# A recurrent graph layer in blocks of eight nodes: three rows' shares summed on GpSimd instead of VectorE

## The diff under test

At the nodes k = 5, 6, 7 of a block and k = 0, 1 of the next one, the shares in the last three rows of that next block are left out of VectorE's multiply and add. GpSimd multiplies them (3 rows, 192 elements) and adds them to a sum of its own, `late`, and after the fifth node adds that sum to `xpb` once. The far loads, and the load and store of the diagonal, are placed between these sums. The first block's own shares stay with VectorE.

```diff
--- before.py
+++ after.py
@@ -234,7 +234,7 @@
         fresh = sb("fresh", [P, 2, T])
         t1, p1 = fresh[:, 0, :], fresh[:, 1, :]
         wide = sb("wide", [P, 2 * BLK + 1, T])
-        p2, p2_far = wide[:, 0:BLK + 1, :], wide[:, BLK + 1:2 * BLK + 1, :]
+        p2, p2_far, late, late_p = wide[:, 0:6, :], wide[:, 6:11, :], wide[:, 11:14, :], wide[:, 14:17, :]
 
         h8 = slots1[:, :, :, :]
         cnt_of = [BLK - 1 - k + (BLK if k >= BLK - LAG else 0) for k in range(BLK)]
@@ -261,6 +261,26 @@
         def mults(n):
 
             return sum(1 for i in range(n + 1) if wide_rows(i) > 0)
+
+        LATE_K = (BLK - 3, BLK - 2, BLK - 1, 0, 1)
+        LATE_ROWS = 3
+
+        def late_rows(n):
+
+            return n % BLK in LATE_K and BLK - LAG <= n < N - LAG
+
+        def late_block(n):
+
+            return (n + LAG) // BLK
+
+        def late_steps(n, summed):
+
+            j = LATE_K.index(n % BLK)
+            return 10 * (late_block(n) - 1) + (2 * j + 1 if summed else max(2 * j, 1))
+
+        def vector_rows(n):
+
+            return wide_rows(n) - (LATE_ROWS if late_rows(n) else 0)
 
         def state_and_next(n):
 
@@ -271,7 +291,7 @@
         s_r2, s_z2, s_omz, s_hc = sem("r2_ready"), sem("z2_ready"), sem("omz2_ready"), sem("hc_ready")
         s_rx, s_zx, s_cc = sem("rx_ready"), sem("zx_ready"), sem("c_terms_ready")
         s_xa, s_p1, s_t1, s_h = sem("xp_known_part"), sem("p1_ready"), sem("t1_ready"), sem("h_and_next_xp_ready")
-        s_p2, s_wide = sem("p2_ready"), sem("wide_added")
+        s_p2, s_wide, s_late = sem("p2_ready"), sem("wide_added"), sem("late_rows_steps")
         s_cf = [sem(f"coef_row{k}") for k in range(BLK)]
         s_ctp, s_cts, s_cst = sem("coef_turned"), sem("coef_copied"), sem("coef_stored")
         s_band = sem("coef_band_loaded")
@@ -355,7 +375,7 @@
         ae_ld = [sem(f"adj_eps_in{i}") for i in range(HALF)]
         ac_ld = [sem(f"adj_conv_in{i}") for i in range(HALF)]
         o_st = [sem(f"o_st{i}") for i in range(HALF)]
-        s_diag_in, s_diag_eps, s_diag_out = sem("diagonal_loaded"), sem("diagonal_plus_eps"), sem("diagonal_stored")
+        s_diag_in, s_diag_out = sem("diagonal_loaded"), sem("diagonal_stored")
         q_x2, q_ht = sem("x2_ready"), sem("first_states_turned")
         q_st = [sem(f"q_st{i}") for i in range(3)]
         q_mv = [sem(f"q_mv{i}") for i in range(3)]
@@ -513,6 +533,8 @@
                     n = m * BLK + k
                     if m < NBLK - 1:
                         sp.wait_ge(s_p2, mults(n))
+                        if late_rows(n):
+                            sp.wait_ge(s_late, late_steps(n, False))
                         if (m + 1) * BLK + k < N - 1:
                             load_coef_row(m + 1, k)
                     if k == BLK - LAG:
@@ -630,23 +652,60 @@
             load_far(0, 1, s_far[0])
             load_far(0, 2, s_far[0])
             load_far(1, 2, s_far[0])
-
-            g.dma_start(diag[:, :].rearrange("t (n a) -> t n a", a=1), bass.AP(adj.tensor, 0, [[N * N, T], [N + 1, N], [1, 1]]),
-                        allow_slow_non_contiguous=True).then_inc(s_diag_in, 16)
-            pool.wait_ge(s_wload3, 16 * NW3)
-            pool.wait_ge(s_diag_in, 16)
-            g.tensor_scalar(diag[:, :], diag[:, :], eps1[0:T, 0:1], 1.0, ALU.add, ALU.add).then_inc(s_diag_eps, 1)
-            pool.wait_ge(s_diag_eps, 1)
-            for u in range(UN):
-                pool.wait_ge(at_out[u], 32 * (T // UN))
-            g.dma_start(bass.AP(ae_scr.tensor, 0, [[N * N, T], [N + 1, N], [1, 1]]), diag[:, :].rearrange("t (n a) -> t n a", a=1),
-                        allow_slow_non_contiguous=True).then_inc(s_diag_out, 16)
-            pool.wait_ge(s_job_read, 4)
-            load_far(0, 3, s_far[0])
-            pool.wait_ge(s_job_read, 8)
-            load_far(1, 3, s_far[0])
-            pool.wait_ge(s_job_read, 12)
-            load_far(2, 3, s_far[1])
+            def add_late(n):
+
+                m, k, block_ = n // BLK, n % BLK, late_block(n)
+                to = block_ * BLK + BLK - LATE_ROWS
+                first_share = k == LATE_K[0]
+                o = (cf_first[k] + to - n - 1) * T
+                pool.wait_ge(s_cf[k], 16 * (m + 1))
+                pool.wait_ge(s_h, n + 1)
+                need(pool, s_late, late_steps(n, False) - 1)
+                g.tensor_tensor(late if first_share else late_p,
+                                first[:, o:o + LATE_ROWS * T].rearrange("p (i b) -> p i b", b=T),
+                                h_t[:, n:n + 1, :].to_broadcast([P, LATE_ROWS, T]), ALU.mult).then_inc(s_late, 1)
+                if not first_share:
+                    pool.wait_ge(s_late, late_steps(n, False))
+                    g.tensor_tensor(late, late, late_p, ALU.add).then_inc(s_late, 1)
+
+            def place_late(block_):
+
+                rows_ = slice(block_ * BLK + BLK - LATE_ROWS, (block_ + 1) * BLK)
+                pool.wait_ge(s_late, 10 * block_ - 1)
+                pool.wait_ge(s_acc_read, 3 * block_)
+                need(pool, s_job_read, sum(1 for job in JOBS if job[0] < block_))
+                g.tensor_tensor(xpb[:, rows_, :], xpb[:, rows_, :], late, ALU.add).then_inc(s_late, 1)
+
+            def load_diagonal():
+                g.dma_start(diag[:, :].rearrange("t (n a) -> t n a", a=1), bass.AP(adj.tensor, 0, [[N * N, T], [N + 1, N], [1, 1]]),
+                            allow_slow_non_contiguous=True).then_inc(s_diag_in, 16)
+
+            def store_diagonal():
+
+                pool.wait_ge(s_wload3, 16 * NW3)
+                pool.wait_ge(s_diag_in, 16)
+                g.tensor_scalar(diag[:, :], diag[:, :], eps1[0:T, 0:1], 1.0, ALU.add, ALU.add).then_inc(s_const, 1)
+                pool.wait_ge(s_const, 8)
+                for u in range(UN):
+                    pool.wait_ge(at_out[u], 32 * (T // UN))
+                g.dma_start(bass.AP(ae_scr.tensor, 0, [[N * N, T], [N + 1, N], [1, 1]]), diag[:, :].rearrange("t (n a) -> t n a", a=1),
+                            allow_slow_non_contiguous=True).then_inc(s_diag_out, 16)
+
+            for m in range(NBLK):
+                for k in range(BLK):
+                    n = m * BLK + k
+                    if late_rows(n):
+                        add_late(n)
+                    if k == LATE_K[-1] and m > 0:
+                        place_late(m)
+
+                        if m == 1:
+                            load_diagonal()
+                        if m == 3:
+                            store_diagonal()
+                        if m in (5, 8, 9):
+                            pool.wait_ge(s_job_read, {5: 4, 8: 8, 9: 12}[m])
+                            load_far(*{5: (0, 3, s_far[0]), 8: (1, 3, s_far[0]), 9: (2, 3, s_far[1])}[m])
 
             def r3(i, read):
 
@@ -1014,7 +1073,9 @@
                 if n % BLK in (0, 1, BLK - 1):
                     need(dve, s_acc_read, added[0])
                 tile = p2_far if n % BLK == BLK - 2 else p2
-                add_rows(n + 2, tile[:, 0:wide_rows(n), :], s_wide, adds)
+                if n % BLK == 2 and n > BLK:
+                    dve.wait_ge(s_late, 10 * (n // BLK))
+                add_rows(n + 2, tile[:, 0:vector_rows(n), :], s_wide, adds)
 
             def add_near(m, first_row, last_row):
                 if first_row == 0:
@@ -1060,7 +1121,7 @@
                     dve.wait_ge(s_t1, n + 1)
                     v.tensor_tensor(h_t[:, n, :], t1, zx, ALU.add).then_inc(s_h, 1)
                 if wide_rows(n):
-                    more = wide_rows(n)
+                    more = vector_rows(n)
                     dve.wait_ge(s_h, n + 1)
                     need(dve, s_wide, adds[0])
                     o = (cf_first[k] + 1) * T
```

## The program it belongs to

```python
d = jnp.sum(adj, axis=-1)
dinv = jnp.where(d != 0, 1.0 / jnp.where(d != 0, d, 1.0), 0.0)
norm_adjT = jnp.swapaxes(adj, 1, 2) * dinv[:, :, None]

def step(h, i):
    x = jnp.take(h_e, i, axis=1)
    row = jnp.take(norm_adjT, i, axis=1)
    x_par = jnp.einsum('bj,bjd->bd', row, h)
    iou = x @ W_ioux.T + b_ioux + x_par @ W_iouh.T + b_iouh
    r, z = jnp.split(iou, 2, axis=1)
    r, z = (jax.nn.sigmoid(r), jax.nn.sigmoid(z))
    hc = jnp.tanh(x @ W_coux.T + b_coux + x_par * r @ W_couh.T + b_couh)
    h_new = z * x_par + (1.0 - z) * hc
    h = jax.lax.dynamic_update_slice(h, h_new[:, None, :], (0, i, 0))
    return (h, None)
h_out, _ = jax.lax.scan(step, h_e, jnp.arange(n))
```

## Where the time went without the edit

| What | Value |
|---|---|
| median of 3 runs | 747.46 us (744.77 to 751.14) |
| the profiled execution | 746.46 us, span 744.7 us |
| busy over the span | PE 93%, DVE 88%, ACT 63%, POOL 33% |
| layer 2, 440 to 480 us | DVE 35.47 us, PE 36.17, ACT 17.01, POOL 0 |
| granted clock, 440 to 480 us | 1.00 |
| L1068, wide multiply, mean | 576 elements 757 ns, 512: 691, 448: 624, 384: 558, 320: 491, 192: 358 |
| L1009, wide add, mean | 576 elements 751 ns, 512: 683, 448: 618, 384: 559, 320: 489, 192: 351 |
| POOL L657, add of 128x2 | 231 ns |
| ACT L774, sigmoid of r at 401.73 us | 0.32 us |
| ACT L780, at 402.42 us | 0.31 us |

### Profiler output for the unedited kernel

The page is one execution under the profiler, slowest core; times in us unless marked ns, Lnnn a source line. Parts: engine busy times, 40 slices in busy tenths (PEclk is TensorE's granted clock), DMA queues, the critical chain, the costliest instruction groups (busy, mean ns, idle before and its releaser), DMA issues. The chain is left out here.

```text
span 744.7 us, 19558 instructions
## 1 busy us (share of the span) xinstructions
PE 692.0 (93%) x4800; PEld 618.2 (83%) x4800; DVE 653.7 (88%) x3043; ACT 466.5 (63%) x1464; POOL 248.1 (33%) x564
## 2 busy tenths in 40 slices
PE   5999999999998988898889999899888999999996
PEld 3999999999987977777777787777777889999994
DVE  6999999999958788888888888888888669999986
ACT  4899999999964344433444334444434368888874
POOL 5566566665527200020001100000000048767752
PEclk9999999999998699999999999999998589999999
DMA  5444444433235754323344333442221132444423
GB/s 156 115 104 120 129 115 104 119 105 104 74 72 143 96 84 123 114 73 107 89 121 120 73 102 99 122 115 78 84 67 64 58 98 72 123 130 126 136 78 93
DMA packets 120278, 76.40 MB, mean 103 GB/s; under 512 B 29128, under 2 KB 111564, under 8 KB 119796
## 3 DMA queue, kind: packets, MB, share of 16 engines
q1 hardware_dynamic: 117640, 73.26, 35.9%
q0 software_dynamic: 1440, 1.38, 1.6%
q10 hardware_dynamic: 1088, 0.52, 0.2%
HBM read 53.78 MB, written 21.33 MB: 101 GB/s over the span
## 5 line engine op out<-in xcount | busy, mean ns | idle before, releaser
L1185 PE MATMUL bank<-xh,w_t 128*128 128x128 f32 (+1 forms) x642 | 138.6, 304 | 4.8 <-ACT xh L763 0.3
L774 ACT ACTIVATE rg<-bank,bias 128x64 f32<-128x64 f32 x128 | 40.2, 314 | 154.8 <-PE bank L1185 154.8
L1185 PEld LDWEIGHTS bank<-xh,w_t 128*128 128x128 f32 x642 | 101.8, 202 | 21.7 <-DVE xh L1054 20.3
L657 POOL TENSOR_TENSOR rs<-mv,epsc 128x2 f32<-128x2 f32 x96 | 22.2, 231 | 208.2 <-DVE mv L1108 207.8
L1185 PE MATMUL bank<-terms,w_t 128*128 128x64 f32 x254 | 56.8, 307 | 25.9 <-DVE terms L1047 24.9
L1185 PEld LDWEIGHTS bank<-terms,w_t 128*128 128x128 f32 x254 | 40.5, 200 | 46.6 <-DVE terms L1047 45.8
L624 POOL DMA_DIRECT2D bdiag<-an_scr x36 | 21.9, 616 | 170.6 <-DVE xh L1080 158.7
L660 POOL TENSOR_TENSOR rs<-rs,mhalf 128x2 f32<-128x2 f32 x96 | 71.7, 746 | 7.5
L1068 DVE TENSOR_TENSOR wide<-first,xh 128x384 f32<-128x384 f32 (+3 forms) x126 | 65.3, 518 | 4.5 <-DVE xh L1054 0.3
L795 ACT ACTIVATE hc<-bank,bias 128x64 f32<-128x64 f32 x128 | 40.1, 313 | 46.3 <-PE bank L1185 44.0
L1009 DVE TENSOR_TENSOR xh<-xh,wide 128x384 f32<-128x384 f32 (+3 forms) x126 | 64.6, 513 | 0.0
(11 more groups left out here) (152 smaller groups left out, 2186.7 us busy)
## 6 DMA issues: line engine op xcount, KB each, us to landing
first<-c_scr SPq DMA_DIRECT2D x15, 320.0 KB, 3.5
first<-c_scr SPq DMA_DIRECT2D x15, 288.0 KB, 4.1
first<-in_adj_dram SPq DMA_DIRECT2D x64, 64.0 KB, 1.8
at_scr<-slots SPq DMA_DIRECT2D x64, 64.0 KB, 1.9
ae_scr<-slots SPq DMA_DIRECT2D x64, 64.0 KB, 1.9
an_scr<-first SPq DMA_DIRECT2D x64, 64.0 KB, 2.1
bdiag<-ae_scr SPq DMA_DIRECT2D x32, 128.0 KB, 2.2
bdiag<-at_scr SPq DMA_DIRECT2D x32, 128.0 KB, 2.3
```

Source lines behind the costliest of these rows:

```text
L657: g.tensor_tensor(rs[:, :, 0:1], mv[:, :, 1:2], epsc[:, 0:2].rearrange("p (a b) -> p a b", b=1), ALU.add).then_inc(q_ve[i], 1)
L774: a.activation(rg[:, :], bR[:, col:col + T], ACT.Sigmoid, bias=bias[:, 2:3]).then_inc(s_r2, 1)
L1185: return mm(out_, l, r, start=start, stop=True, skip_group_check=True)
```

## Expected

VectorE, 88% busy, was taken to bound the closed loop from node to node. Saving 26 us would give 722 us; GpSimd's cost instead made a net loss of 1.2 us a block, 17 us over 14 blocks: 763 us, range 722 to 782.

## On the chip

The kernel now needs 3.1% more time.

| What | Before | After |
|---|---|---|
| median | 746.17 us (744.77 to 751.14, 4 runs) | 770.03 us (767.96 to 772.38, 4 runs) |
| ratio to before | | 1.031 (95% interval 1.0266 to 1.0355) |
| the profiled execution, its span | 746.46, 744.7 us | 769.71, 768.0 us |
| DVE busy over the span | 653.7 us | 670.7 us |
| POOL busy over the span | 248.1 us | 357.7 us |

What follows compares the result with a forecast made beforehand.

Steps and rivals of the forecast that it cites:

- The saving: VectorE's multiply and add, three rows fewer, at five nodes of eight: about 0.35 us a node, 26 us over some 75 nodes.
- The cost: GpSimd's 192-element operations, twice a node: each stream, if it holds VectorE up, costs 0.35 us.
- the placing: GpSimd's add where its sum is placed, once a block: adds about 0.15 us.
- The rows that it was drawn from: Profile rows before: a two-SBUF-input VectorE operation took 0.33 us begun 0.10 us after a GpSimd SBUF read, 0.28 otherwise.
- Its net in a block: Nodes 5, 6, 7 each lose 0.35 us, 0 and 1 come out even, placing adds 0.15: 1.2 us a block.
- the even result that VectorE's PSUM reads were to bring: At nodes 0 and 1 VectorE reads PSUM beside GpSimd's stream, so cost and gain come out even.
- far loads and the placing's wait: Far loads and the wait for GpSimd's placing were said to have us to spare either way.
- The strongest way to the other side: The two engines' streams hardly hold each other up, with waits like 0.05 us: about 724 us; chance of faster 0.34.

## Review

### Why the prediction was right

The forecast was 763 us and slower, out of a saving of 26 us and a larger cost, and the time came out at 770.03 us, 23.9 us above before. The direction, the mechanism and the size of the main terms held; one term was missing, and one block too few was counted.

**The main cause.** A VectorE operation with two SBUF inputs waits while GpSimd runs an operation that reads SBUF. With the sums kept and only their operations turned into fills of nearly the same length (686 ns against 763) and the same waits, the kernel took 728.62 us, not 770.03: the reads cost 41 us and turn a gain of 2.3% into a loss of 3.1%. With the same two-input operations on a tile that nobody else uses, it took 770.7 us: it isn't the data. The product rx (state sum times reset gate, 128x64) took 0.22 us before, 0.61 and 0.59 us (medians) at the seventh and eighth node of a block after, and 0.22 us beside a fill. In the kernel as changed, 126 such products (of both gates) began inside a GpSimd operation, and each ended 0.07 to 0.12 us behind it. GpSimd's operations here have two SBUF inputs; in layer 1, before the change, VectorE was held up in the same way beside a GpSimd operation with one.

**The saving.** It was put at 0.35 us at each of five nodes in a block of eight (k = 5, 6, 7 and 0, 1 of the next block), 26 us in all. Beside the fills the five steps were 0.30 to 0.40 us shorter, 1.8 us a block, which over 15 blocks is 27 us. Of these, 20 us were left in the time (728.62 against 748.99 us for the kernel before with the store of the diagonal and the last far loads moved alone). The other 7 are in the traces: the steps to nodes 14 to 19 were 4.9 us longer (TensorE waited 1.9 us for adjacency, and its granted clock was 0.50 from 264 to 276 us), and those to nodes 33 and 34 were 2.3 us longer, with a wait of 8.7 us for stored states where it was 5.7. That VectorE's rows were on the path is seen a second time: with them put back beside GpSimd's sums, each of the five steps was 0.40 us longer than in the change, at a granted clock of 1.00 in both.

**The cost.** It was taken as 0.35 us for each GpSimd operation. VectorE's waiting products are longer by 0.39 us (0.61 against 0.22). Over a block the change lost 1.25 us where the fills gained 1.81, so ten GpSimd operations cost 3.1 us; the forecast's terms add up to 2.95 (three nodes at 0.7, two at 0.35, and 0.15 for the placing, GpSimd's one add of its sum into `xpb`). The term was nearly right in size. The rows that it was drawn from, a VectorE operation of 0.33 us beside a GpSimd one against 0.28 alone, say more than that a wait exists: the operation ended at 62.80 us, 0.14 us behind GpSimd's end, just as the one beside the placing does after.

**Its net in a block.** 1.2 us was forecast and 1.25 us measured, but the nodes differ from those forecast. Node 5 was to lose 0.35 us and came out even, because it has one GpSimd operation, not two: its first share needs no add. Nodes 6 and 7 lost 0.37 and 0.40, as forecast; node 0 lost 0.09, near the even result that VectorE's PSUM reads were to bring, and node 1, with the placing, 0.39 where 0.15 was forecast. Two errors of the breakdown cancelled in its sum, which was luck. The sum was then taken over 14 blocks, though the change touches 15 (75 nodes, as the forecast's saving has it): 18.8 us and not 17.

**The missing term.** The forecast said that far loads and the placing's wait had time to spare, and no wait for either shows in the traces as a cost; it said nothing of the store of the diagonal, which the change moves from block 1 to block 3. There it lies just ahead of the first far sum: the states that the sum needs took 12.4 us to be stored, where they took 3.7 us before, and TensorE waited 7.1 us. With the store and the last far loads moved alone, the kernel before rose from 745.16 to 748.99 us (ratio 1.0042, 1.0018 to 1.0066), with a wait of 5.7 us. These 3.8 us and the 2 us of the block left out make up most of the 7 us that the forecast fell short by; the rest, about 1 us, isn't assigned. With the store moved up to behind node 9 the changed kernel took 770.64 us, no gain: TensorE then waited 7.3 us for adjacency.

**The strongest way to the other side**, that the two engines hardly hold each other up and the time is 724 us, is what the kernel with fills shows: 728.62 us. It would have been right for a GpSimd operation that reads nothing.

The Trainium skill, "SBUF — State Buffer", section "Who interferes with whom", says that a VectorE instruction with two SBUF inputs contends with a GpSimd instruction that reads SBUF and not with one that only writes it, and that whoever comes first has the shared ports for the whole instruction. The runs agree: waiting VectorE operations of 64 and 128 elements end 0.07 to 0.15 us after GpSimd's, fills hold nothing up, and where VectorE's multiply came first, GpSimd's ended 0.45 us behind it. An add with one PSUM input keeps its median of 347 ns. The rule alone would make the change slower; the time had to come from the rows.

### What to carry to other kernels

Work moved from VectorE to GpSimd comes free only if VectorE's operations of that time have an input in PSUM, or GpSimd's read nothing from SBUF. Otherwise count what a waiting VectorE operation loses, up to the end of GpSimd's: here 0.39 us, and 0.3 us on the path for each GpSimd operation of 0.6 to 0.9 us. Three rows of 64 took 0.2 us off each VectorE operation, so the exchange lost. And when an issuing engine gets new work, look at every transfer whose place moves with it, above all stores in small pieces: ask what else is under way at the new place and who waits for that. Two executions of one kernel can also differ in their granted clock in the same stretch; compare it before a difference between steps is given a cause.

### What the runs showed of the hardware

- A fill of 704 elements takes GpSimd 686 ns and leaves VectorE's two-input products of 64 elements at 0.22 us, so GpSimd's writes alone do not hold them up.
- The wait goes both ways. GpSimd's multiply of 192 elements took 0.64 us beside a VectorE multiply of 128 elements and 0.91 us beside one of 384, which had begun 0.1 us earlier: it ended 0.45 us behind VectorE's in both.
- A store of 32 KB in pieces of one element (4 bytes) took 14.0 to 21.0 us to land over all seven kernels, 17.6 in the one before and 20.3 in the one after. In these two, rows and states of 256 to 320 KB issued while it was under way landed in 8.5 to 12.4 us, where such ones otherwise take 3 to 5.
- In the kernel after, TensorE was busy for 0.9 us of the 8 from 318 to 326 us. Its granted clock was 0.50, the lower of the two levels, from 322 to 330 us; at 334 us it was full again. Windows after (us, busy of PE, PEld, DVE, ACT, POOL, granted clock, DMA share, GB/s):

```profile
318.00:322.00 4.00, 0.49 (x3) 0.30 (x2) 2.20 (x8) 0.72 (x3) 1.47 (x2) 0.94 0.63 146
322.00:326.00 4.00, 0.41 (x2) 0.44 (x3) 0.00 (x0) 0.00 (x0) 0.00 (x0) 0.50 0.53 139
326.00:330.00 4.00, 4.00 (x21) 4.00 (x21) 1.80 (x6) 0.31 (x1) 1.09 (x2) 0.50 0.06 7
...
334.00:338.00 4.00, 3.93 (x29) 3.26 (x29) 3.53 (x15) 1.56 (x7) 0.00 (x0) 1.00 0.47 155
```

With full work TensorE began 21 matmuls in 4 us at 0.50 and 29 at 1.00. So a wait can cost more than its length: 7.1 us were waited, and the steps to nodes 33 and 34 were 8.7 us longer, of which the lower clock is a part. A standstill isn't the only thing ahead of a fall: in the kernel before, the granted clock was 0.50 from 240 to 252 us, and TensorE had been busy for 3.37 us of the 4 from 236 to 240 us.
